# Eleven tables by one-hot matmul, feature columns in two sides, and a gram of two samples per matmul

## What was changed

`N_ONEHOT` goes from 10 to 11, so fifteen features are gathered. `cols` becomes 128 x 2 x 27 x 260: a feature's samples lie side by side, and each tile's samples are in two sides of 64, so that an eviction writes runs of 64. The separate transposed dense features go away; the first layer reads them from `cols`. Groups ahead of the first gram are all evicted by VectorE, those behind it by ScalarE. A gram matmul takes two samples (54 by 54 columns, stride 260 elements) in two column tiles of 64; a tile is four parts of 32 samples in two banks. Since the wanted values of the second sample lie at other columns for half the partitions, the pick has six operations for a part. The opening loads and splits the first table in halves, ScalarE makes the high part, warm-up matmuls are put behind the first ids, and the loads of the weights come after all the tables.

```diff
-HALVES = 2
-GH = QG // HALVES
+SIDES = 2
+PARTS = 4
+GP = QG // PARTS
+BANKS = 2
 TR = 125
 ROWS = [1000, 1000, 12500, 125000, 1000, 1250, 12500, 1000, 12500, 12500, 1250, 12500, 1000, 1250,
         1250, 1000, 1000, 12500, 12500, 1250, 1250, 12500, 1250, 1000, 1000, 1250]
-N_ONEHOT = 10
+N_ONEHOT = 11
...
-WARM = 11
+WARM = 5
+WARM_ON = 5
+HT = P // 2
+COLS = TILES * HT + 4
...
-    onehot onehot group onehot dense onehot group group onehot onehot group onehot group
-    onehot onehot group group onehot group group gram group gram group gram group gram gram
-    gram group mlp1 mlp2 group mlp1 mlp3 group group mlp2 gram gram mlp3 mlp1 mlp2 mlp3 mlp1
+    onehot onehot dense group onehot group onehot group onehot group onehot group onehot group
+    onehot group onehot group onehot group onehot group gram gram gram gram group gram gram gram gram group
+    gram gram gram gram mlp1 group mlp2 mlp1 group mlp3 mlp2 group group gram gram gram gram mlp3 mlp1 mlp2 mlp3 mlp1
     mlp2 mlp3
...
-    by_dve = [n for n, s in enumerate(moves) if s[0] == "group" and s[2] % 2 == 0]
+    by_dve = [n for n, s in enumerate(moves) if s[0] == "group" and n < EARLY]
...
-        dense_t = sb("dense_t", [D, TILES, P])
         emb = sb("emb", [P, TILES, len(GATHERED), D])
-        cols = sb("cols", [D, TILES, P, NF])
+        cols = sb("cols", [D, 2, NF, COLS])
...
-                return cols[:, s[1], :, at:at + len(GROUPS[s[2]])].rearrange("d p f -> d f p")
-            return cols[:, :, :, 0 if s[0] == "dense" else 1 + s[1]]
+                return cols[:, :, at:at + len(GROUPS[s[2]]), s[1] * HT:(s[1] + 1) * HT].rearrange("d e f w -> d f e w")
+            return cols[:, :, 0 if s[0] == "dense" else 1 + s[1], 0:TILES * HT].rearrange("d e (t w) -> d t e w", w=HT)
...
+            for part in FIRST:
+                load_table(0, part)
+            load_table(1, (0, ktiles(1)))
             sp.dma_start(dense_sb[:], dense.rearrange("(p t) d -> p t d", t=TILES)).then_inc(s_dense, 16)
-            for j in range(2, N_ONEHOT // 2):
-                load_table(j)
+            for j in range(2, N_ONEHOT):
+                load_table(j, (0, ktiles(j)))
...
-            for j in range(N_ONEHOT // 2, N_ONEHOT):
-                load_table(j)
...
+            for _ in range(WARM_ON):
+                nc.tensor.matmul(ring[0][:, :], warm[:, 0:P], warm[:, :], start=True, stop=True)
...
-                    _, t, half = s
-                    if half == 0:
+                    _, t, part = s
+                    if part == 0:
 
                         at = max(moves.index(("onehot", N_ONEHOT - 1)),
                                  moves.index(("group", t, len(GROUPS) - 1)))
                         for engine in (True, False):
                             pe.wait_ge(*empties(max(m for m in range(at + 1) if (m in by_dve) == engine)))
-                    if t == 0:
+                    if t == 0 and part < BANKS:
                         pe.wait_ge(s_clear, 1)
                     else:
-                        pe.wait_ge(s_z, HALVES * (t - 1) + half + 1)
-                    for g in range(GH):
-                        for q in range(QUADS):
-                            x = cols[:, t, QG * q + GH * half + g, :]
+                        pe.wait_ge(s_z, PARTS * t + part - BANKS + 1)
+                    for g in range(GP):
+                        for side in range(SIDES):
+                            at = t * HT + QG * side + GP * part + g
+                            x = cols[:, :, :, at].rearrange("d e f -> d (e f)")
                             last = nc.tensor.matmul(
-                                gram[half][32 * q:32 * q + NF, NF * g:NF * (g + 1)], x, x,
-                                start=True, stop=True, tile_position=(0, 32 * q))
+                                gram[part % BANKS][64 * side:64 * side + 2 * NF, 2 * NF * g:2 * NF * (g + 1)], x, x,
+                                start=True, stop=True, tile_position=(0, 64 * side))
...
+            def first_hi(half):
+
+                a, b = FIRST[half]
+                act.wait_ge(s_first[half], 32)
+                nc.scalar.activation(table_hi[:, 0, a:b, :], table[:, 0, a:b, :], ACT.Copy).then_inc(s_hi0, 1)
+
+            ids_down(0)
+            first_hi(0)
             act.wait_ge(s_const, 16)
             share(0)
+            first_hi(1)
             n = 0
             for s in steps:
                 if s in moves:
-                    if s[0] == "dense":
-                        act.wait_ge(*filled(n))
-                        nc.scalar.activation(dense_t[:], column_in(n), ACT.Copy)
                     if s[0] == "onehot" and s[1] + 1 < N_ONEHOT:
+                        ids_down(s[1] + 1)
                         part_hi(s[1] + 1)
                         share(s[1] + 1)
...
+            def split(j, a, b, half, done):
+
+                if j:
+                    dve.wait_ge(*loaded(j))
+                else:
+                    dve.wait_ge(s_first[half], 32)
+                dve.wait_ge(*high_part(j, half))
+                if j >= 2:
+                    dve.wait_ge(s_ohused, 2 * (j - 1))
+                nc.vector.tensor_tensor(table_lo[:, j % 2, a:b, :], table[:, j % TB, a:b, :],
+                                        table_hi[:, j % 2, a:b, :].bitcast(f32), ALU.subtract).then_inc(done, 1)
...
-                    if half == 0:
+                    _, t, part = s
+                    if part == 0:
 
                         at = max(moves.index(("onehot", N_ONEHOT - 1)),
                                  moves.index(("group", t, len(GROUPS) - 1)))
                         for engine in (True, False):
                             pe.wait_ge(*empties(max(m for m in range(at + 1) if (m in by_dve) == engine)))
-                    if t == 0:
+                    if t == 0 and part < BANKS:
                         pe.wait_ge(s_clear, 1)
                     else:
-                        pe.wait_ge(s_z, HALVES * (t - 1) + half + 1)
-                    for g in range(GH):
-                        for q in range(QUADS):
-                            x = cols[:, t, QG * q + GH * half + g, :]
+                        pe.wait_ge(s_z, PARTS * t + part - BANKS + 1)
+                    for g in range(GP):
+                        for side in range(SIDES):
+                            at = t * HT + QG * side + GP * part + g
+                            x = cols[:, :, :, at].rearrange("d e f -> d (e f)")
                             last = nc.tensor.matmul(
-                                gram[half][32 * q:32 * q + NF, NF * g:NF * (g + 1)], x, x,
-                                start=True, stop=True, tile_position=(0, 32 * q))
+                                gram[part % BANKS][64 * side:64 * side + 2 * NF, 2 * NF * g:2 * NF * (g + 1)], x, x,
+                                start=True, stop=True, tile_position=(0, 64 * side))
                     last.then_inc(s_gram, 1)
                 elif s[0] == "mlp1":
                     t = s[1]
@@ -359,9 +383,9 @@
 
                     for m in range(N1):
                         o = h1_ps[m // 2][:, (m % 2) * P:(m % 2 + 1) * P]
-                        nc.tensor.matmul(o, w1d_sb[:, m * P:(m + 1) * P], dense_t[:, t, :],
+                        nc.tensor.matmul(o, w1d_sb[:, m * P:(m + 1) * P], cols[:, :, 0, t * HT:(t + 1) * HT],
                                          start=(m % 2 == 0), stop=False, skip_group_check=True)
-                    pe.wait_ge(s_zt[t % 2], 16 * (t // 2 + 1))
+                    pe.wait_ge(s_zt[t % 2], 32 * (t // 2 + 1))
                     for m in range(N1):
                         o = h1_ps[m // 2][:, (m % 2) * P:(m % 2 + 1) * P]
                         for c in range(ZC):
@@ -397,21 +421,25 @@
 
         @block.scalar
         def _(act):
+            act.dma_start(ids_row[:], ids_rows).then_inc(s_idrow, 16)
             act.dma_start(pick_sb[:], pick).then_inc(s_pick, 16)
             act.dma_start(const_sb[:], consts).then_inc(s_const, 16)
 
             act.wait_ge(s_warm, 1)
             nc.scalar.activation(unread[:], warm[0:1, 0:1], ACT.Copy)
 
-            def share(j):
-
-                k = ktiles(j)
+            def ids_down(j):
+
                 act.wait_ge(s_idb, j + 1)
                 if j >= TB:
                     act.wait_ge(s_oh, 2 * (j - TB + 1))
                     act.wait_ge(s_dist, 2 * (j - TB + 1))
                 nc.scalar.activation(ids_near[:, j % TB, :], id_ps[j % 2][0:TR, :], ACT.Copy
                                      ).then_inc(s_near_ids, 1)
+
+            def share(j):
+
+                k = ktiles(j)
                 act.wait_ge(s_near_ids, j + 1)
                 if j:
                     act.wait_ge(s_oha, j)
@@ -428,21 +456,28 @@
 
             def part_hi(j):
 
-                act.wait_ge(s_table[j % TB], 32 * (j // TB + 1))
+                act.wait_ge(*loaded(j))
                 if j >= 2:
                     act.wait_ge(s_ohused, 2 * (j - 1))
```

(148 more changed lines are left out.)

## The program it belongs to

```python
e = jnp.stack([tbl_f[ids[:, f]] for f in range(26)], axis=1)      # 512 samples, 26 tables of 128 columns
combined = jnp.concatenate([dense[:, None, :], e], axis=1)        # 512 x 27 x 128
z = jnp.einsum('bfd,bgd->bfg', combined, combined)[:, iu, ju]     # the 351 pairs above the diagonal
h = jnp.maximum(jnp.concatenate([z, dense], axis=1) @ W_top1 + b_top1, 0.0)   # 479 -> 512
h = jnp.maximum(h @ W_top2 + b_top2, 0.0)                         # 512 -> 256
y = h @ W_top3                                                    # 256 -> 1
```

## Baseline

| what | before |
|---|---|
| median of three runs | 124.01 us (122.39 to 124.13) |
| profiled execution, its own time | 121.36 us |
| its span | 119.6 us |
| busy over the span: TensorE, VectorE, ScalarE, GpSimd | 98.9, 59.7, 63.3, 67.4 us |
| busy from 9 to 57 us: TensorE, VectorE, ScalarE | 44.18, 33.44, 45.95 of 48 us |
| first gram matmul, last gram matmul of tile 2 ends, first of tile 3 | 63.84, 83.62, 98.22 us |
| picks of tile 2 end | 85.07 us |
| last gather issued | 88.48 us |
| VectorE copy of 128 x 1 from PSUM | 155 ns |
| granted TensorE clock, mean of the span | 0.929 |

### Its profile

The page is one execution under the profiler, slowest core; times in us unless marked ns, Lnnn a source line. Parts: engine busy times, 40 slices in busy tenths (PEclk is TensorE's granted clock), DMA queues, the critical chain, the costliest instruction groups (busy, mean ns, idle before and its releaser), DMA issues.

```text
span 119.6 us, 3446 instructions
## 1 busy us (share of the span) xinstructions
PE 98.9 (83%) x1485; PEld 78.6 (66%) x1485; DVE 59.7 (50%) x123; ACT 63.3 (53%) x79; POOL 67.4 (56%) x68
## 2 busy tenths in 40 slices
PE   5919999998959997989798657645999995799992
PEld 1307687785636574757576545544999995798991
DVE  6469739845955828894944373313701153402111
ACT  4089699999999999999916404000014250011010
POOL 0777778777778777777777777776770000000000
PEclk9995999999999999999999999855599999959999
DMA  3999799983545384111122144244423000031000
GB/s 58 276 270 244 191 300 307 270 240 102 134 125 147 115 221 103 47 44 44 44 59 62 44 125 123 62 134 104 123 63 82 5 0 5 5 99 32 0 5 1
DMA packets 7813, 13.20 MB, mean 110 GB/s; under 512 B 3977, under 2 KB 5129, under 8 KB 7798
## 3 DMA queue, kind: packets, MB, share of 16 engines
q1 hardware_dynamic: 5584, 8.67, 25.7%
q0 software_dynamic: 2048, 4.20, 13.9%
q10 hardware_dynamic: 166, 0.11, 0.6%
HBM read 12.12 MB, written 0.85 MB: 109 GB/s over the span
## 4 chain that ended last, share of the span: by engine, by line
PE 49%; ACT 25%; issue 20%; DVE 4%; ACTq 0%
PE gram L345 11%; PE h_ps L369 11%; ACT distance L420 8%; PE ring L310 8%; ACT table_hi L434 7%; PE h_ps L386 6%; ACT cols L450 4%; PE h_ps L362 4%; ACT ids_near L413 4%; PE ring L283 4%; PE ring L326 3%; DVE onehot L489 2%; PE h_ps L394 2%; ACT onehot L426 1%; DVE table_lo L502 1%
## 5 line engine op out<-in xcount | busy, mean ns | idle before, releaser
L258 POOL DMA_INDIRECT emb<-tbl,ids_sb x64 | 67.2, 1049 | 21.8 <-issue 19.2
L489 DVE TENSOR_SCALAR onehot<-ids_near 125x512 fp32r<-125x512 f32 x62 | 23.4, 433 | 17.0 <-ACT ids_near L413 17.0
L310 PE MATMUL ring<-onehot,table_hi 125*128 125x512 f32 x58 | 19.4, 419 | 5.4 <-DVE table_hi L496 2.4
L345 PE MATMUL gram<-cols 128*27 128x27 f32 x1024 | 13.2, 200 | 10.0 <-issue 9.8
L450 ACT ACTIVATE cols<-ring 128x512 f32<-128x512 f32 x12 | 14.5, 1211 | 12.9 <-PE ring L326 9.5
L310 PE MATMUL ring<-onehot,table_lo 125*128 125x512 f32 x58 | 18.9, 412 | 0.6 <-DVE table_lo L502 0.4
L345 PEld LDWEIGHTS gram<-cols 128*27 128x27 f32 x1024 | 11.5, 112 | 12.0 <-issue 11.4
L310 PEld LDWEIGHTS ring<-onehot,table_hi 125*128 125x128 f32 x58 | 10.8, 197 | 9.1 <-issue 6.7
L457 ACT ACTIVATE h<-h_ps 128x256 f32<-128x256 f32 x4 | 1.5, 384 | 26.5 <-PE h_ps L369 26.5
L310 PEld LDWEIGHTS ring<-onehot,table_lo 125*128 125x128 f32 x58 | 11.0, 197 | 4.9 <-DVE table_lo L502 2.7
L420 ACT ACTIVATE distance<-ids_near,const_sb 125x512 f32<-125x512 f32 x20 | 13.4, 715 | 0.3
(11 more groups left out here) (38 smaller groups left out, 91.5 us busy)
## 6 DMA issues: line engine op xcount, KB each, us to landing
table<-tbl SPq DMA_DIRECT2D x9, 448.0 KB
emb<-tbl,ids_sb POOLq DMA_INDIRECT x64, 3.4
z_dram<-z SPq DMA_DIRECT2D x4, 208.0 KB
w1z_sb<-w1z SPq DMA_DIRECT2D x1, 702.0 KB
zt<-z_dram SPq DMA_DIRECT2D x4, 175.5 KB
table<-tbl SPq DMA_DIRECT2D x1, 560.0 KB
w_sb<-w SPq DMA_DIRECT2D x1, 512.0 KB, 7.4
table<-tbl SPq DMA_DIRECT2D x9, 52.0 KB
```

Of the source, the lines that this page charges most:

```text
L258: nc.gpsimd.indirect_dma_start(emb[:, t, n, :], None, tables[f], bass.IndirectOffsetOnAxis(ap=ids_sb[:, t, f:f + 1], axis=0),).then_inc(s_ ...
L310: last = nc.tensor.matmul(bank_of(n)[:, :], part[:, j % 2, row, :], onehot[:, (2 * j + half) % OHB, row - rows[0], :], start=(row == 0 and ...
L345: last = nc.tensor.matmul(gram[half][32 * q:32 * q + NF, NF * g:NF * (g + 1)], x, x, start=True, stop=True, tile_position=(0, 32 * q))
L489: last = nc.vector.tensor_scalar(onehot[:, h % OHB, c, :], ids_near[:, j % TB, :], float(row), None, ALU.is_equal)
```

## On the chip

Slower: a run takes 4.8% more time than it did.

The changed kernel takes 127.99 us (127.77 to 128.43, four runs), the kernel before 123.2 us (121.98 to 124.13, four runs): ratio 1.048, interval 1.042 to 1.054. The ratio is larger than that of the medians because it leaves out executions in a slower state, two of the four of the kernel before (124.01 and 124.13 us). The changed kernel is slower, and above the predicted range.

The account below looks back on a forecast made before the run. TensorE, about 54 us, was longest over eleven tables, VectorE's picks the limit in the grams; 1.3 us gained in front, 0.8 lost in grams and 0.7 in the tail, less 0.7 for spared stops, gave 123.3 us, range 119.0 to 127.2.

Parts of the forecast that it names:

- The opening: Start of the kernel before the tables: about 1 us shorter, so the first gram near 62.5 us instead of 63.8.
- the sum: Whole kernel: 1.3 us gained in front, 0.8 lost in the grams, 0.7 in the tail, together about nothing.
- VectorE's picks: Grams: six operations a part, 1.8 us a part, 7.2 a tile; VectorE the limit, about 22 us for three tiles.
- strongest way to slower: Tables and grams: nearly full engines, handoffs and strided gram matmuls would give 128 us; slower by over 2% had chance 0.20.
- full engines per table: Table stage, within the way to slower: all three engines nearly full per table; no size of its own.
- handoffs of 0.4 us on each of eleven: Table stage, within the way to slower: handoffs cost 0.4 us on each of eleven tables.
- strided gram matmuls outlasting the picks: Grams, within the way to slower: matmuls with strided operands last longer than the picks; no size of its own.
- price of eleven tables: Table stage: eleven cost about what ten did; ScalarE 52 us, TensorE about 54 us, VectorE 4.5 us a table.
- the 0.88 us of transposes: Table stage: TensorE's transposes per table, part of its near 4.8 us a table.
- The stops: Grams: TensorE stands still 1.80 us after each 128 records, no releaser shown; half the records should remove most stops.
- The tail: End of the kernel: TensorE's last gram part waits for banks, so the tail grows by some 0.7 us.
- stops spared in the layers: Layers behind the grams: half the gram instructions may spare TensorE stops there too; 0.7 us taken off.

## Afterwards

### Why the prediction was wrong

It forecast 123.3 us, level with before; the kernel took 127.99, 1.048 of the kernel before (1.042 to 1.054).

**The main cause: two costs that the sum left out.** The gram of two samples reads its 54 columns with a stride of 1040 bytes. Records then start every 53 ns; with the same 54 columns side by side they start every 26 ns, and a part (32 samples, 32 records) takes 1.0 us instead of 1.8. And the loads of the weights, moved behind all the tables, held up one gather, on which TensorE stood for 3.5 us, with a lower clock behind it. Putting the loads back gave 3.6 us (124.38), taking the stride away as well, with the first layer's dense features in a copy of their own, another 3.3 (121.03). The stride taken away alone, in one run, brought nothing to the time (129.31 us): the loads were still late, evictions took 1.1 us again, and the first layers, which there read the dense features with a stride, took 3.7 us more in all.

**The step that failed first: TensorE's gram had no term.** The prediction divided the number of records by two, gave them no time of their own, and called VectorE's picks (its copies out of the gram banks, six a part) the limit, 1.8 us a part. The picks were sized rightly: 1.82 us. But TensorE takes 1.8 us a part itself, and the two in turn, over two banks, take about 1.9, with three groups of transposes between the parts. Grams of tiles 0 to 2 until the last pick took 25.7 us (65.76 to 91.5), forecast 22. Of the gathers it said only that they end before they are needed, and so the loads of the weights had no term either. Its strongest way to slower gave 128 us, the time measured, for three things together: full engines per table, handoffs of 0.4 us on each of eleven, and strided gram matmuls outlasting the picks. The first two cost nothing, as the first gram came at 61.6 us with the loads put back, ahead of the 62.5 forecast. Only the last came about, and it had no price of its own; the late loads made up the rest, so that this number fits is luck.

The Trainium skill, Advanced Engine Details and Errata, section Memory Cachelines, says that SBUF has lines of 16 bytes and that an access pattern with fewer than two hits a line is slowed. This case agrees for TensorE's operands: weight loads of 54 columns go from 130 to 197 ns and matmuls from 213 to 281 when the stride is 1040 bytes, and the pace falls by a factor of two. Both operands have the stride here, so the runs do not say which of them costs the pace.

**What the picks hide.** Half the gram pace is worth less than it looks. With the columns side by side 32 records need 1.0 us, but the next part came only 1.7 us after the one before, the time of six picks, and TensorE waited 7.5 us for VectorE. So the forecast of about 22 us for three tiles bound by VectorE holds for the kernel without the stride: from 67.83 to the last pick at 89.70 us, 21.9. The old gram and its three picks, put back alone with the new layout kept, brought 124.74 us; together with the weight loads put back, 119.04 us, 0.973 of the kernel before (0.963 to 0.984). That is 2.0 us below the double gram without stride (four runs each, 117.97 to 120.10 against 119.72 to 121.57), so even freed of the stride, two samples per matmul with six picks and longer evictions gained nothing over one sample with three. What is left then, eleven tables, the opening and the cheaper evictions, is the part of the change that gains.

**The opening and the tables.** Forecast: first gram at 62.5 us. It came at 65.8, and at 61.6 with the loads put back, TensorE busy 51.62 of 52 us. A table took TensorE 4.61 us (from the ids matmul at 40.38 us to the next at 44.99) where 4.8 was forecast; the 0.88 us of transposes counted for each table were those of two groups, and the new order has one per table. The opening is 1.3 us shorter (the ids matmul behind the first table starts at 12.80 us instead of 14.09), forecast 1. So the price of eleven tables was nearly right, and the missed term is where the 1.5 MB of weights land. Before, they were issued at 14 to 17 us, when no gather was waited for; now at 40 to 44 us, with the gather needed at 45. A gather that landed 7.98 us after its issue, with a DMA share of 0.95, is what TensorE waited for. With the loads put back the first gram came 4.2 us earlier: 3.5 us of that wait were gone and 1.4 us of a lower granted clock behind it (0.74), less 0.7 by which the tables ran later there.

**The stops.** Half the records did remove most of TensorE's idle time with no releaser in the grams: 9.8 us before, 1.7 after. With the gram of one sample put back, and the loads, 8.2 us of it are there again. But 28.3 busy us stand where 13.2 stood, so the 8.1 us of stops saved are more than spent.

**The tail.** The forecast was 0.7 us more. Grams of tile 3 took 7.4 us instead of 4.5. Behind them 1.6 us came back. The granted clock was higher there; these are the stretches behind tile 3's grams, before and then after (the clock is the first number behind the five engines):

```profile
102.70:119.00 16.30, 14.35 (x111) 13.88 (x108) 3.06 (x10) 1.50 (x4) 0.00 (x0) 0.90 0.09 26
```

```profile
111.30:126.00 14.70, 12.75 (x110) 12.28 (x108) 3.73 (x14) 1.50 (x4) 0.00 (x0) 1.00 0.10 28
```

The 24 matmul records of the first layer right behind tile 3's grams took 4.47 us before, at a granted clock of 0.61, and 2.84 us after, at 1.00; before, TensorE had stood for 1.99 us just ahead of them in the grams. The prediction took 0.7 us off for stops spared in the layers; what came back was 1.6, and by the clock.

Not settled: the cause of the stops without a releaser was not tried; the runs show only that they are few with 512 gram records and back with 1024.

### What to carry to other kernels

When a layout moves a stride from one engine's writes to another's reads, price both: here an eviction got 0.6 us shorter and the gram matmuls came at half the pace. When work moves to a form with fewer instructions, time the form itself before naming another engine as the limit. And ask of each big load that is moved what small transfer is waited for while it lands.

### What the runs showed of the hardware

- Side by side, two column tiles of 54 columns take a record every 53 ns, and both in one tile one every 101 ns: two tiles halve the time of one.
- Two samples in one matmul bring TensorE no speed by themselves: 26 ns a sample without stride, 27 ns with one sample per matmul in four tiles. A pair's gram is four blocks of 27 by 27, of which two are unused, and it has two tiles where one sample has four.
- The price of a stride depends on the form. With 54 columns in two tiles it doubles the spacing (26 to 53 ns); with 27 columns in four tiles it goes from 13 to 15 ns. The single records get longer in both forms: weight loads from 130 to 197 ns and from 105 to 152, matmuls from 213 to 281 and from 188 to 232.
- A moving operand of 128 columns with a stride of 216 bytes takes 407 ns a record instead of 275, and eight records 2.08 instead of 1.16 us, though the weights there are contiguous.
- Behind a stop of TensorE of 3.5 us the granted clock was 0.74, and the same transposes and table matmuls took 5.63 us instead of 4.26.
